# A gated state-space layer with a mixture of experts on eight cores: a denser order of the lead products, a last fold in two parts, bias products on separate rows, and one silu for z's gate

### What does this kernel compute?

```python
def xattn(ctx, z):                       # ctx (4,512,256), z = layernorm(x)
    u = silu(causal_conv(in_proj_w @ ctx) + conv_b)
    dt_lo, Bm, Cm = split(x_proj_w @ u)
    delta = softplus(dt_proj_w @ dt_lo + dt_proj_b)
    state = state * exp(delta * A) + (delta * u) * Bm      # 16 states a channel, over the sequence
    y = sum_n(state * Cm) + D * u
    return y * silu(z)

def ffn(v):                              # v = layernorm(x), 8 experts, top 2, and a shared one
    combine = top-2 weights of softmax(v @ gate_w.T), normalised
    h = gelu(v @ wd + bd) * combine
    return h @ wu + combine @ bu + gelu(v @ ws_d.T + bs_d) @ ws_u.T + bs_u

x = x + tanh(g_xattn[0]) * xattn(ctx_1024, layernorm(x))
x = x + tanh(g_ffn[0]) * ffn(layernorm(x))
```

### Which lines change?

- The lead units come three a block from the start (9, 12, 15, ... ) where they were 2 a block for most of the scan, so the last comes in block 7 instead of block 10. Folds, picks and gates have new places in the orders: chunk gates come after scan halves 12, 18 and 27 (18, 23 and 29 before), and `pick` of chunks 2 and 3 uses PSUM bank 4 and waits for an earlier gate.
- Block 11 is weighed on VectorE too, and no longer on GpSimd.
- The first pick is issued as one product for the first block and three later ones. The last fold is issued in two parts; the first needs only the first half of the last block.
- Silu of z was made of Exp, Ln, Exp on ScalarE and five products on GpSimd. Now four Silu activations with scale and bias do it after scan half 9, with a table load ahead and one behind.
- The norm's mean and reciprocal deviation are spread over the partitions by products of a broadcast column with the identity, in place of a product of ones with a diagonal that VectorE made.
- The combine weights of the two token tiles lie on rows 0 to 31 and 32 to 63 after their transpose, and the biases are loaded twice; the two bias products read 32 rows each, run back to back ahead of the shared expert's products, and the transpose comes at up product 11 instead of 16.

```diff
 N_HALVES = N_BLOCKS * HALVES
-WEIGHED_ON_DVE = (5, 8, 15)
+WEIGHED_ON_DVE = (5, 8, 11, 15)
 FIRST_UNITS = 9
-AHEAD = 11
-CATCH_UP = 3
+UNITS_PER_BLOCK = 3
 START_LATE = (2,)
-GATE_AT = {18: 0, 23: 1, 29: 2}
-AFTER_GATE_ON_ACT = {0: ("scan", 22), 1: ("scan", 27), 2: ("scan", 30)}
+GATE_AT = {12: 0, 18: 1, 27: 2}
+AFTER_GATE_ON_ACT = {0: ("scan", 17), 1: ("scan", 21), 2: ("scan", 29)}
 EXPS_AHEAD, DECAYS_AHEAD = 3, 3
 DECAYS_FROM = 3
-Z_AFTER_HALF = {5: "exp_z", 8: "log_z", 10: "sigmoid_z"}
+SILU_AFTER_HALF = 9
 FOLD_FIRST_AT = 13
 DU_ON_PE = {2: 3}
 DU_ON_ACT = {2: 4, 3: 7}
 KEEP_ON_ACT = {0: 1, 4: 2}
 KEEP_LAST_AFTER_SUMS = 6
 SUMS_AT = {0: 6}
-DOWN_BEFORE_FOLD = 5
+PICK_AT = {9: 1, 14: 2}
 DOWN_BEFORE_STATES = 6
-SHARED_LATE = 2
 ROWS_FROM = 22
...
-    if j == 0:
-        return FIRST_UNITS
-    return min(len(LEADS), AHEAD + 2 * j - max(0, CATCH_UP - j))
+    return min(len(LEADS), FIRST_UNITS + UNITS_PER_BLOCK * j)
...
             yield "weigh", HALVES * j
-        yield from (("multiply", i) for i in range(first, middle))
         if j == 0:
             yield "start", 0
             yield "clear", 2
+        yield from (("multiply", i) for i in range(first, middle))
         if HALVES * j in GATE_AT:
...
                 yield "row_sum", k - ROWS_FROM
-        if what == "scan" and k in Z_AFTER_HALF:
-            yield Z_AFTER_HALF[k], 0
+        if what == "scan" and k == SILU_AFTER_HALF:
+            yield "silu_z", 0
         if what in ("scan", "weigh"):
...
     yield from outers(8, 9)
-    yield from weighs(2, 3)
+    yield from weighs(2, 4)
     yield from outers(9, 10)
-    yield from weighs(3, 4)
+    yield from weighs(4, 5)
     yield from outers(10, 12)
-    yield from weighs(4, 6)
-    yield "gate", 0
-    yield from outers(12, 13)
-    yield from weighs(6, 7)
-    yield from outers(13, 14)
-    yield from weighs(7, 8)
+    yield from weighs(6, 8)
+    yield from outers(12, 14)
+    yield from weighs(9, 10)
     yield from outers(14, 16)
-    yield from weighs(8, 16)
+    yield from weighs(10, 16)
...
             yield "du", 2
-        if (m - 2) % per_chunk == per_chunk - 1 and m > per_chunk + 1:
-            yield "pick", (m - 2) // per_chunk
+        if m in PICK_AT:
+            yield "pick", PICK_AT[m]
         if m == per_chunk:
             yield "sum", m - 1
             yield "du", 3
+            yield "pick_first", 0
+        yield "arg", 2 * m + 1
+        if m == per_chunk:
             yield "pick", 0
-        yield "arg", 2 * m + 1
-        if m != per_chunk:
+        else:
             yield "sum", m - 1
         if m == FOLD_FIRST_AT:
             yield "skip", 0
             yield "fold", 0
-    yield from (("down", (e, 0)) for e in (4, 5, 0, 1))
+    yield from (("down", (e, 0)) for e in (4, 5))
     yield "sum", pairs - 1
+    yield from (("down", (e, 0)) for e in range(4))
     yield "skip", 1
     yield "fold", 1
+    yield from (("down", (e, 0)) for e in (6, 7))
     yield "pick", NW - 1
-    yield from (("down", (e, 0)) for e in (2, 3))
-    yield from (("down", (e, 0)) for e in (6, 7))
-    yield "down", (NX, 0)
-    yield "tokens", 0
-    yield "squares", 0
-    yield from (("down", (e, 1)) for e in range(0, DOWN_BEFORE_FOLD))
-    yield "down", (NX, 1)
+    yield from (("down", (e, 1)) for e in range(0, 8))
+    for c in range(2):
+        yield "down", (NX, c)
+        yield "tokens", c
+        yield "squares", c
     yield "skip", 2
     yield "fold", 2
-    yield from (("down", (e, 1)) for e in range(DOWN_BEFORE_FOLD, 8))
-    yield "tokens", 1
-    yield "squares", 1
-    yield "skip", NW - 1
     yield from (("down", (e, 2)) for e in range(0, DOWN_BEFORE_STATES))
-    yield from (("down", (NX, c)) for c in range(2, SHARED_LATE))
+    yield "down", (NX, 2)
     yield "tokens", 2
     yield "squares", 2
-    yield "fold", NW - 1
-    yield "turn", 0
-    yield "turn", 1
-    yield "turn", 2
-    yield from (("down", (NX, c)) for c in range(SHARED_LATE, NW))
-    yield "tokens", 3
-    yield from (("down", (e, 2)) for e in range(DOWN_BEFORE_STATES, 6))
-    yield "squares", 3
-    yield from (("down", (e, 2)) for e in range(6, 8))
-    yield from (("down", (e, 3)) for e in range(0, 1))
+    yield "skip", NW - 1
+    yield "fold_first", NW - 1
+    yield "fold_last", NW - 1
+    yield from (("turn", c) for c in range(NW - 1))
+    yield "tokens", NW - 1
+    yield "down", (NX, NW - 1)
+    yield "squares", NW - 1
+    yield "turn", NW - 1
     yield "spread", 0
-    yield "turn", 3
-    yield from (("down", (e, 3)) for e in range(1, 3))
+    yield from (("down", (e, 2)) for e in range(DOWN_BEFORE_STATES, 8))
+    yield from (("down", (e, 3)) for e in range(0, 2))
     yield "spread", 1
-    yield from (("down", (e, 3)) for e in range(3, 8))
+    yield from (("down", (e, 3)) for e in range(2, 8))
...
 Y_BANK = 4
-PICK_BANKS = (0, 4, 4, 0)
+PICK_BANKS = (0, 4, 4, 4)
 STAT_BANK, MEAN_BANK = 6, 7
...
 UPS = [(e, t) for e in range(NE) for t in range(TT)]
+COMB_TURNED_AT = 11
 WARM_BANK = 4
...
             sp.dma_start(z[:], xz.rearrange("(c p) d -> p c d", p=P)).then_inc(z_loaded, DMA)
-            sp.dma_start(b_up[0:NE, :], up_b).then_inc(up_loaded, DMA)
+            for t in range(TT):
+                sp.dma_start(b_up[t * BLOCK:t * BLOCK + NE, :], up_b).then_inc(up_loaded, DMA)
             sp.dma_start(w_down[:, 0:NW // 2], down_w[:, 0:NW // 2]).then_inc(down_loaded, DMA)
...
-            link(nc.gpsimd.memset(comb[:, :, NX:NE], 1.0))
+            link(nc.gpsimd.memset(comb_by_tile[:, :, NX:NE], 1.0))
             assert made[0] == POOL_CONSTS, made
             pool.wait_ge(act_consts, 2)
-            def scale_z():
+            def scale_of_z():
                 pool.wait_ge(z_step, NW + 1)
                 nc.gpsimd.tensor_scalar(z_rstd[:], z_mv[:, :, 1], EPS, None, ALU.add).then_inc(z_scale, 1)
                 pool.wait_ge(z_scale, 1)
                 nc.gpsimd.tensor_tensor(z_rstd[:], z_rstd[:], minus_half.broadcast_to([P, NW]), ALU.pow).then_inc(z_scale, 1)
                 pool.wait_ge(z_scale, 2)
-                for c in range(NW):
-                    nc.gpsimd.tensor_scalar(z[:, c, 0:HALF], z[:, c, 0:HALF], z_mv[:, c, 0:1], z_rstd[:, c:c + 1], ALU.subtract, ALU.mult
-                                            ).then_inc(z_scaled, 1)
+                nc.gpsimd.tensor_tensor(z_shift[:], z_mv[:, :, 0], z_rstd[:], ALU.mult).then_inc(z_scale, 1)
+                pool.wait_ge(z_scale, 3)
+                nc.gpsimd.tensor_scalar(z_shift[:], z_shift[:], -1.0, None, ALU.mult).then_inc(z_scale, 1)
...
-            def gate_z():
-                pool.wait_ge(z_act, 3)
-                pool.wait_ge(z_scaled, NW)
-                nc.gpsimd.tensor_tensor(z_gate[:], z_gate[:], z[:, :, 0:HALF], ALU.mult).then_inc(z_ready, 1)
             def make_diag_a(c):
...
-            def exp_z():
-                act.wait_ge(z_scaled, NW)
-                nc.scalar.activation(z_gate[:], z[:, :, 0:HALF], ACT.Exp, scale=-1.0).then_inc(z_act, 1)
-            def log_z():
-                act.wait_ge(z_act, 1)
-                nc.scalar.activation(z_gate[:], z_gate[:], ACT.Ln, bias=one).then_inc(z_act, 1)
-            def sigmoid_z():
-                act.wait_ge(z_act, 2)
-                nc.scalar.activation(z_gate[:], z_gate[:], ACT.Exp, scale=-1.0).then_inc(z_act, 1)
+            def silu_z():
+                nc.scalar.preload_act_table_set("silu_and_others")
+                act.wait_ge(z_scale, 4)
+                for c in range(NW):
+                    nc.scalar.activation(z_gate[:, c], z[:, c, 0:HALF], ACT.Silu, scale=z_rstd[:, c:c + 1], bias=z_shift[:, c:c + 1]
+                                         ).then_inc(z_ready, 1)
+                nc.scalar.preload_act_table_set("natural_log_exp_and_others")
...
                 if c >= 2:
-                    act.wait_ge(picked, c - 1)
+                    act.wait_ge(picked, c)
                 nc.scalar.activation(lead_sum[:, c % 2].rearrange("p (e g) -> p e g", g=GROUPS),
...
             keep_residual(0)
-            keep_residual(1)
             act.wait_ge(norm_spread, 2)
             nc.scalar.activation(rstd[:], ps[:, SPREAD_BANK, HALF:2 * HALF], ACT.Copy).then_inc(rstd_ready, 1)
+            keep_residual(1)
...
-                dve.wait_ge(picked, c + 1)
+                dve.wait_ge(picked, 1 if (c, last) == (0, 1) else c + 2)
                 dve.wait_ge(outer_ready, BLOCKS * c + last)
...
             assert norms[0] == NORM_VAR
-            norm(nc.vector.tensor_tensor(diag_t[:, 0], ident[:, None, :].broadcast_to([P, TT, P]), mean_t.broadcast_to([P, TT, P]), ALU.mult))
-            assert norms[0] == NORM_MEAN
             find_best(0, logits)
             first_of_best(0, best)
-            dve.wait_ge(rstd_raised, 1)
-            norm(nc.vector.tensor_tensor(diag_t[:, 1], ident[:, None, :].broadcast_to([P, TT, P]), rstd_t.broadcast_to([P, TT, P]), ALU.mult))
-            assert norms[0] == NORM_STEPS
             settle()
```

(97 more changed lines are left out.)

### What did one profiled run look like?

How to read it: one execution, slowest core, us unless ns; L and a number is a source line. 1 busy time by engine, 2 the same in 40 slices (tenths; PEclk the granted TensorE clock), 3 DMA queues, 4 the chain that set the end, 5 groups by cost and what they waited for, 6 DMA issues and landing times.

```text
span 131.4 us, 2230 instructions; the slowest of 8 cores (130.8 to 131.4 us)
## 1 busy us (share of the span) xinstructions
PE 116.4 (89%) x732; PEld 64.8 (49%) x732; DVE 108.7 (83%) x185; ACT 82.5 (63%) x176; POOL 103.7 (79%) x77
## 2 busy tenths in 40 slices
PE   6779998899989899985599956999999999999990
PEld 6434854434454235422155324599698787434430
DVE  5119987799869999999999999998892289999942
ACT  3138484998865988999684694869991145450000
POOL 5899999989999999999999999999992026650000
PEclk9999999999999999999999999999999999999999
DMA  3999810568888663989731796000000000000004
GB/s 115 193 251 284 341 65 10 160 109 211 276 232 212 228 102 65 267 219 324 207 49 36 195 319 210 2 0 0 5 0 0 0 2 5 0 0 0 0 4 155
DMA packets 5775, 15.94 MB, mean 121 GB/s; under 512 B 586, under 2 KB 1514, under 8 KB 5124
## 3 DMA queue, kind: packets, MB, share of 16 engines
q1 hardware_dynamic: 5764, 15.80, 43.2%
HBM read 11.05 MB, written 0.56 MB: 88 GB/s over the span
## 4 chain that ended last, share of the span: by engine, by line
PE 57%; DVE 21%; issue 8%; ACT 7%; DMA 4%; SPq 1%; DVEq 1%; ACTq 0%
PE ps L1353 12%; PE ps L1303 11%; PE ps L1191 8%; DVE lead L945 7%; PE ps L1134 5%; PE ps L1249 4%; DMA home<-in_ctxT 4%; DVE home L965 4%; DVE ps L965 4%; PE ps L1209 3%; PE ps L1154 3%; ACT ps L780 3%; ACT ps L795 2%; DVE home L971 2%; PE ps L1220 2%
## 5 line engine op out<-in xcount | busy, mean ns | idle before, releaser
L1191 PE MATMUL ps<-diag_a,suffix 128*128 128x512 f32 x64 | 33.6, 626 | 2.7 <-DVE lead L945 1.9
L795 ACT ACTIVATE ps<-dd_own,home 128x255 f32<-128x255 f32 x64 | 27.9, 468 | 3.8 <-DVE home L965 2.1
L669 POOL TENSOR_TENSOR home<-dd_own,b_own 128x1024 f32<-128x1024 f32 x12 | 28.0, 2371 | 0.6 <-DMA dd_own<-dd 0.6
L965 DVE TENSOR_TENSOR_SCAN home<-ps,home 128x512 f32<-128x512 f32 x20 | 24.1, 1214 | 0.0
L677 POOL TENSOR_TENSOR home<-home,c_own 128x1024 f32<-128x1024 f32 x10 | 23.5, 2362 | 0.0
L780 ACT ACTIVATE ps<-ps 128x512 f32<-128x512 f32 x32 | 18.3, 574 | 8.2 <-PE ps L1191 8.2
L945 DVE TENSOR_TENSOR lead<-ps,du_t 128x512 f32<-128x512 f32 x32 | 21.4, 678 | 0.8 <-ACT ps L780 0.6
L1303 PE MATMUL ps<-x,w_down 128*128 128x256 f32 x72 | 17.8, 387 | 0.9 <-DVE lead L945 0.7
L1191 PEld LDWEIGHTS ps<-diag_a,suffix 128*128 128x128 f32 x64 | 10.1, 189 | 13.1 <-issue 12.4
L1353 PE MATMUL ps<-w_up,diag_a 128*128 128x512 f32 x36 | 16.0, 594 | 0.0
L1303 PEld LDWEIGHTS ps<-x,w_down 128*128 128x128 f32 x72 | 13.0, 190 | 3.6 <-issue 2.2
(11 more groups left out here) (139 smaller groups left out, 173.7 us busy)
## 6 DMA issues: line engine op xcount, KB each, us to landing
dd_own<-dd SPq DMA_DIRECT2D x16, 256.0 KB, 5.2
w_down<-in_down_w SPq DMA_DIRECT2D x2, 1152.0 KB, 10.7
home<-in_down_rows SPq DMA_DIRECT2D x1, 2048.0 KB, 8.7
w_up<-in_up_w SPq DMA_DIRECT2D x1, 1280.0 KB
z<-in_xz SPq DMA_DIRECT2D x1, 1024.0 KB, 11.1
w_up<-in_up_w SPq DMA_DIRECT2D x1, 1024.0 KB
home<-in_ctxT SPq DMA_DIRECT2D x2, 256.0 KB, 4.2
x<-in_xT SPq DMA_DIRECT2D x1, 512.0 KB, 8.0
```

The source lines that it names most:

```text
L669: nc.gpsimd.tensor_tensor(block_states(j).rearrange("p (s l) -> p s l", l=HALF), dd_own[:, j % DD_RING, 1, None, :].broadcast_to([P, OWN, ...
L795: nc.scalar.activation(decay_bank(h)[:, k * HALF + 1:(k + 1) * HALF], dd_own[:, j % DD_RING, 0, 1:HALF], ACT.Exp, scale=a_own[:, j, s:s + ...
L965: nc.vector.tensor_tensor_scan(to, decay_bank(h), half_states(h), 0.0, ALU.mult, ALU.add).then_inc(scanned, 1)
L1191: nc.tensor.matmul(ps[:, bank, :], suffix[:, c, t * P:(t + 1) * P], diag_a[:, c, g * GROUP:(g + 1) * GROUP, :].rearrange("p n e -> p (n e) ...
```

### What were the times without the change?

| | us |
|---|---|
| median of 3 runs | 133.16 (132.93 to 133.16) |
| the profiled execution, own time | 133.15 |
| its span, slowest core | 131.4 |
| spans of the eight cores | 130.8 to 131.4 |
| TensorE busy | 116.4 (89% of the span) |
| VectorE busy | 108.7 (83%) |
| GpSimd busy | 103.7 (79%) |
| ScalarE busy | 82.5 (63%) |

### What did the forecast say?

VectorE's weighings, then TensorE's late last fold, were taken to set the end. Up products 0.3 us sooner (fold 2.4 sooner, last weighing 2.1 later), bias products -0.9, routing -0.3: -1.5, giving 131.7 us, range 130.2 to 133.3.

### Did it help?

Slower: a run takes 12.3% more time than it did.

The changed kernel takes 149.94 us (median of 4, 149.32 to 151.82) against 133.16 us before. The ratio is 1.1233 with a 95% interval of 1.1198 to 1.1267, so it is 12% slower. Ratios here leave out executions in which one die ran over 1% longer than the other at a lower clock. The profiled execution took 149.32 us, and its slowest core, core 1, has a span of 147.6 us. The spans of the eight cores, 130.8 to 131.4 us before, now run from 142.8 to 147.6 us, and the granted TensorE clock, 0.998 or more before, is 0.907 on the slowest core and 0.952 on the quickest ones.

The account below looks back on a forecast made before the run.

Parts of the forecast that it names:

- Silu at +0.2 us: ScalarE: silu with its two table loads occupies the engine, but while VectorE weighs block 5; delays the last weighing by 0.2 us.
- Pick behind the gate at +0.8 us: TensorE: the pick of chunk 2 waits for a gate and holds up exponents queued behind it; estimated +0.8 us.
- Full clock throughout: TensorE: the forecast named no clock change and had no term for one.
- Leads that finish sooner: TensorE: does its down products during the scan, leaving half the last fold (0.93 of 1.86 us) after the last weighing.
- Weighing block 11 on VectorE at +1.9 us: VectorE: two added 0.69 us products with their waits and clears delay the last weighing by 1.9 us.
- The last weighing 2.1 us later: End of the last weighing, called T: first pick, block 11, pick of chunk 2 and silu together move it 2.1 us later.
- Tail shorter by 3.6 us: After the last weighing: savings of 2.4 us at the fold, 0.9 at the bias products and 0.3 in routing.
- 2.4 for the fold: Last gate: begins with the fold's end about T+1.0 where it began at T+3.4, 2.4 us sooner relative to T.
- 0.9 for the bias products: TensorE at the end: two bias products on separate rows overlap instead of standing in sequence, -0.86 us.
- 0.3 for routing: Routing steps: smaller savings, counted as -0.3 us.
- The first pick: Before the first scan: only a quarter of its 1.05 us is done there, -0.8 us.
- The strongest way to the other side, two stalls of 2 us: Pick's wait and silu each stall VectorE some 2 us, bias products do not overlap: 134.2 us; slower given 0.13.

### Why was the prediction wrong?

The forecast was 131.7 us, 1.5 us faster; the kernel became 16.8 us slower (149.94 against 133.16 us). The main cause: on the slowest core TensorE stands idle for 3.14, 2.35 and 2.70 us and works at half clock behind each of these stretches, through exponents, folds and down products that VectorE then waits for. With the three stretches filled with idle products of about the same length and nothing else changed, the kernel took 139.86 us at full clock (ratio 1.0516, against 1.1233), so the half clock is 10 of the 16.8 us. The other 6.7 us weren't taken apart; the waits themselves and the work that moved to VectorE must be in them, less what the tail gained. The changed kernel's slowest core shows a granted clock of 0.50 from 67 to 70 us, 0.57 to 74 us, and 0.50 from 78 to 82 us and from 102 to 114 us. The 32 instructions of a fold take 3.57 us at half clock and 1.91 us at full clock.

The Trainium skill, "TensorE: Matmul & The Clock Gate", section "Part 1: The HAM clock gate (the "warmup" mystery)", says that a hardware monitor passes half or all of the array's clock pulses by how busy the array has lately been. The two levels in this trace, 0.50 and 1.00, agree with it, and so does the filled kernel, whose mean clock is 0.995 or more on every core.

Step by step:

- **Silu at +0.2 us: failed.** The argument was that the silu and its table loads occupy ScalarE while VectorE weighs block 5. VectorE did weigh block 5 then, but what counts stands behind the silu for another engine: the copy of the lead sums out of their bank, for which TensorE idled 3.14 us before its next lead sum. The two table loads (1.28 us each) and four activations (2.08 us) are one block of 4.7 us, where Exp, Ln and Exp of about 1.1 us each stood apart before. Putting the old gate of z back gave 5.4 us (144.55 us), and the silu alone in the old kernel cost 3.7 us (136.98 against 133.32 us), though only 0.6 to 1.1 us on the cores whose clock stayed full. The Trainium skill, "ScalarE: Activation LUTs", section "What ACT_TABLE_LOAD costs", gives about 1283 ns for a load, and the trace agrees with 1.28 us. The Trainium skill adds there a drain of about 1380 ns, which makes 2.66 us for each switch; the trace doesn't show it, as the first activation starts 0.02 us after the load ends, and the measurement decides.
- **Pick behind the gate at +0.8 us: direction right, size wrong.** The pick of chunk 2 waited for the first gate, and all later exponents behind it in TensorE's order. Moving it ahead of the first fold, with the old gate of z, gave 3.3 us (144.55 to 141.26 us). With the silu in place the same move gave 0.8 us at most: TensorE then idled 5.12 us for the lead sums. One idle stretch had hidden the other, so neither edit shows its worth alone.
- **Full clock throughout: failed, and it was not said.** All terms of the sum used durations from rows at full clock. The kernel before had TensorE busy without a gap from 82 us on to the up products. The change was seen as one that lets TensorE finish its queue early; that a finished queue leaves it idle, and at half clock when the critical folds come, was not asked. TensorE idled 2.70 us ahead of the first shared down product, which waits for block 11, and the third fold behind it took 3.6 us.
- **Leads that finish sooner: they didn't.** The last lead sum starts at 86.76 us in the changed kernel and started at 82.26 us before. With the old gate of z and the pick ahead it starts at 79.75 us, so the denser order does bring the leads forward once the two waits are gone.
- **Weighing block 11 on VectorE at +1.9 us: the work is there, but its removal gives nothing.** Block 11 takes VectorE 4.0 us (96.1 to 100.1 us), where two plain scans take 2.3. With the old gate of z, the pick ahead and the third gate two scans later, the weighing back on GpSimd left the time at 141.3 us (141.22 before it), since the third fold then waited 2.44 us for GpSimd. The third gate put two scans later had changed nothing either (141.26 to 141.22 us): the wait moved from VectorE's third gate to its last. Both were tried with half clock in the last chunks, so their price at full clock isn't known.
- **The last weighing 2.1 us later: it came 17.4 us later.** VectorE's six long waits add up to 16.0 us; block 11 adds about 1.7, and the first scan starts 1.35 us sooner. The 1.1 us left weren't traced.
- **Tail shorter by 3.6 us (2.4 for the fold, 0.9 for the bias products, 0.3 for routing): 1.2 us.** The last gate begins 2.4 us after the last weighing where it began 3.4 us after it, so the fold gained 1.0 of the 2.4 us. Its first part did not run ahead of the last weighing: gates and down products of the third chunk came late, and all 32 instructions ran in one piece of 1.91 us. From that gate to the up products (they start at 127.4 us) it is 8.3 us, against 8.1 before, so the routing saved nothing on the path. The bias products on separate rows did overlap, 1.06 us for two in place of 1.73, so 0.67 of the 0.86 us. The first pick, 0.39 in place of 1.05 us, came nearly as forecast too (0.66 of the 0.8 us).
- **The strongest way to the other side, two stalls of 2 us: right places, wrong sum.** It was put at 134.2 us, but its own terms give 135.6 us (131.7, with the pick at 2 and not 0.8, the silu at 2 and not 0.2, and 0.9 for the bias products). It left out the half clock as well.

What stays open: the repaired orders still took 141.3 us with half clock in the last chunks. No kernel with the old gate was run with its waits filled, so how much of those 8 us is the clock was not measured by itself. Dense lead units without the earlier fold and gates weren't tried.

### What carries over to other kernels?

Ask of each engine that is relieved where its idle time will lie, and what it does next. If TensorE idles for 2 to 3 us just ahead of critical products, price those at half clock as well; here that was 10 us, more than the three idle stretches (8.2 us) themselves. On an in-order engine, price a long block (a table load and back) by what stands behind it for any other engine, not by whether its main consumer has work. Where a wait can't be removed, idle products of its length are a cheap test of the clock's share; take their length from a trace first.

### What did the runs show of the hardware?

- Cores that ran the same instructions got different clocks: in one execution of the changed kernel 0.907 on core 1 (147.6 us) and 0.952 on core 6 (143.0 us). Behind the wait of 3.1 us for the lead sums all eight cores fell to half clock, three of them one product later than the others, and the first fold took 2.46 to 3.64 us in place of 1.93. Behind the wait of 2.35 us cores 0 and 6 kept the full clock and the other six fell. Behind the wait of 2.70 us all eight fell, and only on core 1 did the half clock last through the down products after the fold (5.04 us, 3.26 on the others). TensorE's timeline on core 0 of the changed kernel:

```profile
69.33 3.10 PE L1223 MATMUL ps<-home,fold 128*32 128x256 f32 x32
...
75.84 1.03 PE L1193 MATMUL ps<-pick,lead_sum 128*128 128x4 f32 x8 [2.35 <-DVE x L958]
```

- The slowest core was a different one in each of five executions of the changed kernel (0, 1, 2, 6 and 7, with 147.6 to 150.1 us), while the quickest core of each took 139.9 to 142.9 us. The metric takes the slowest core, so a kernel with such waits pays nearly the worst case each time.
- The length of a single wait doesn't settle whether the clock falls. The kernel before kept it at 1.00 with TensorE idle for 1.58 and 1.09 us between 59.6 and 64.1 us, by this row of it (same columns as above). In the same kernel with the silu alone TensorE idled 1.58, 1.09, 0.79 and 1.42 us on every core; the clock fell behind these on five of eight cores and stayed full on three.

```profile
60.00:80.00 20.00, 15.74 (x142) 7.15 (x142) 19.53 (x30) 14.02 (x31) 20.00 (x10) 1.00 0.63 193
```

- Products with a stationary tile of zeros, added into a bank in use, held the clock at 1.00 just as products of ones did.
- Two products of 32 rows each, on rows 0 to 31 and 32 to 63 and into different banks, overlap: 1.06 us for both, 1.73 us for two on all rows, with single instructions of 0.59 to 0.69 us against 0.59. The Trainium skill, "TensorEngine Tiling (Array Packing)", section "Available Configurations", lists four row tiles of 32 rows, and the trace agrees for two of them.
